# Node sums loaded in groups of seven blocks with the work on each group behind its load, and the next message product between carry and prefix operation

**Profile.** One profiled execution on the slowest core, in us unless ns is written; L12 is line 12 of the kernel. 1 busy time (PEld: TensorE's weight loads), 2 busy tenths in 40 slices (PEclk: granted clock), 3 DMA queues, 4 the chain that ended last, 5 costly groups with the idle time before them and its releaser, 6 DMA issues. The chain is left out here.

```text
span 7773.7 us, 151479 instructions
## 1 busy us (share of the span) xinstructions
PE 3649.7 (47%) x48110; PEld 2987.9 (38%) x48110; DVE 5641.1 (73%) x9242; ACT 1130.2 (15%) x1269; POOL 5068.3 (65%) x5224
## 2 busy tenths in 40 slices
PE   7967977766563000596755563000333333333331
PEld 7845656666463000465655453000222222222221
DVE  2868999999899995399999899995134444444442
ACT  0000000000003774000000003774011111111110
POOL 0057777788777402577776777776277777777775
PEclk9999976677887555558899896555555555555555
DMA  5034455788888974247765888995123333333332
GB/s 194 0 60 125 132 176 196 246 291 274 288 280 282 316 276 165 49 132 222 224 182 157 273 281 280 329 327 197 28 74 79 78 79 79 79 79 79 79 79 53
DMA packets 627958, 1324.58 MB, mean 170 GB/s; under 512 B 181951, under 2 KB 286949, under 8 KB 624667
## 3 DMA queue, kind: packets, MB, share of 16 engines
q1 hardware_dynamic: 342938, 910.93, 35.3%
q0 software_dynamic: 174048, 205.59, 13.3%
q10 hardware_dynamic: 110880, 207.04, 7.3%
HBM read 822.14 MB, written 500.89 MB: 170 GB/s over the span
## 5 line engine op out<-in xcount | busy, mean ns | idle before, releaser
L613 POOL DMA_INDIRECT got<-table,src_i x3232 | 3214.0, 994 | 1021.6 <-issue 984.8
L1621 POOL DMA_INDIRECT e_got<-b_table,e_index x1616 | 1525.3, 944 | 499.9 <-issue 400.8
L1658 DVE TENSOR_TENSOR e_pre<-e_a,e_got 128x256 f32<-128x256 f32 x404 | 172.7, 427 | 1098.0 <-DMA e_got<-b_table,e_index 1079.7
L1704 PE MATMUL e_tp<-ident,e_pre 128*128 128x128 f32 x808 | 277.4, 447 | 1143.1 <-DVE e_pre L1658 1143.1
L1075 PE MATMUL fp<-pp,x_t 128*128 128x98 bf16 x9696 | 540.0, 222 | 338.2 <-DVE x_t L1032 171.4
L1401 DVE TENSOR_TENSOR_SCAN s_run<-s_same,msg 128x1552 f32<-128x1552 bf16 x202 | 684.1, 3387 | 7.0
L1365 ACT ACTIVATE acc<-s_run 128x1552 f32<-128x1552 f32 x202 | 602.6, 2983 | 349.8 <-DVE s_run L1401 327.6
L1075 PEld LDWEIGHTS fp<-pp,x_t 128*128 128x128 bf16 x9696 | 508.5, 106 | 369.6 <-issue 193.4
L1704 PEld LDWEIGHTS e_tp<-ident,e_pre 128*128 128x128 f32 x808 | 117.0, 204 | 1217.7 <-issue 654.2
L1256 PE MATMUL segps<-ident,last 128*97 128x128 f32 x2 | 1.0, 501 | 1237.4 <-PEq L137 1237.4
L1713 PE MATMUL e_mp<-w_sb,e_hid 64*128 64x64 f32 x3232 | 452.5, 430 | 222.2 <-ACT e_hid L1730 161.7
(11 more groups left out here) (268 smaller groups left out, 7852.1 us busy)
## 6 DMA issues: line engine op xcount, KB each, us to landing
rows<-acc SPq DMA_DIRECT2D x202, 776.0 KB, 3.9
s_back<-flow SPq DMA_DIRECT2D x202, 528.0 KB
u_lo<-edge_hots SPq DMA_DIRECT2D x202, 512.0 KB
x_ti<-lane_hots SPq DMA_DIRECT2D x202, 512.0 KB
flow<-got ACTq DMA_DIRECT2D x138, 528.0 KB
got<-table,src_i POOLq DMA_INDIRECT x3232
row_starts<-zero ACTq DMA_DIRECT2D x202, 256.0 KB
edge_hots<-g_lo SPq DMA_DIRECT2D x101, 512.0 KB
```

The costliest lines, as they stand in the source:

```text
L613: pool.indirect_dma_start(got[:, r, t], None, table, bass.IndirectOffsetOnAxis(ap=src_i[:, b * BT + t:b * BT + t + 1], axis=0)).then_inc(g ...
L1621: pool.indirect_dma_start(got[:, u, t], None, b_table, bass.IndirectOffsetOnAxis(ap=index[:, u, t:t + 1], axis=0)).then_inc(gathered[u], 16)
```

**Old kernel.**

| what | value |
| --- | --- |
| time, median of 3 runs | 7781.74 us (7779.99 to 7786.81) |
| profiled execution: its time, its span | 7775.78 us, 7773.7 us |
| busy share of the span | VectorE 73%, GpSimd 65%, TensorE 47%, ScalarE 15% |
| messages, from the first prefix operation of layer 1 to the last of layer 2 | 2440.9 to 5370.6 us, 202 batches |
| `L1401`, prefix operation | 684.1 us in 202 operations, 3387 ns each |
| `L1390`, product with features | 247.4 us, 1225 ns each |
| `L1392`, product with attributes | 138.4 us, 685 ns each |
| `L1396`, carry | 77.2 us, 382 ns each |
| moved by DMA | 1324.58 MB, mean 170 GB/s |

**Reference program.**

```python
def _kgconv(x, src, dst, e, W, b, ai_w, ai_b, aj_w, aj_b, ew_w, ew_b):
    x = x @ W.T + b
    ...
    alpha = ex / (s[src] + 1e-16)            # one weight per edge
    msg = alpha * (x_j + e)
    out = jax.ops.segment_sum(msg, dst, num_segments=N_NODES)
    return jax.nn.relu(out)
...
e = r @ rel_w.T + rel_b                      # 32 attributes per edge to 64 features
x = _kgconv(feat, src, dst, e, ...)          # layer 1
x = jax.nn.relu(x)
x = _kgconv(x, src, dst, e, ...)             # layer 2
...
edge_messages = h @ W2 + b2                  # edge convolution
out = jax.ops.segment_max(edge_messages, dst, num_segments=x.shape[0])
...
x = x + _L1_gnn_ref(h, edge_index, ...)
```

**Modification.**

`node_rows` no longer has a block of its own: its loads stand in the block of the work that uses them, and every seven loads count on their own semaphore (`fetched[j]`). In `convolved` TensorE waits for the semaphore of its group before it turns that group. At the end of the kernel VectorE does its three operations for each group of seven blocks behind the group's load, and SyncE stores each group by itself; the last, partial block has its own store as before. In the messages the function `batch` is cut into four, `vectors` (`L1390`), `attributes` (`L1392`), `carry` and `prefix`, and the loop issues them as carry of batch b - 1, vectors of b, prefix of b - 1, attributes of b. The weights' copy to PSUM (`shares`) waits until the products before it are done. Loads and stores of the message batches, their ring of four and the work of ScalarE are as they were.

```diff
--- before.py
+++ after.py
@@ -1382,19 +1382,25 @@
                     for k in range(2):
                         dve.memset(same[:, k, :, 0:1], 0.0).then_inc(scanned, 1)
 
-                    def batch(b, r, turn, since):
-                        k = r % 2
+                    def vectors(b, r, turn, since):
                         dve.wait_ge(loaded[r], 32 * turn)
                         dve.wait_ge(scanned, b + 2)
-                        w = share[:, bass.ds(b * BT - since * BT, BT)]
-                        dve.tensor_tensor(msg[:, k, 0:D + 1].rearrange("p f t -> p t f"), back[:, r, :, 0:D + 1],
-                                          bcast(w, [P, BT, D + 1]), ALU.mult).then_inc(msg_ready, 1)
-                        dve.tensor_tensor(msg[:, k, D + 1:M].rearrange("p f t -> p t f"), att[:, r],
-                                          bcast(w, [P, BT, R]), ALU.mult).then_inc(msg_ready, 1)
+                        dve.tensor_tensor(msg[:, r % 2, 0:D + 1].rearrange("p f t -> p t f"), back[:, r, :, 0:D + 1],
+                                          bcast(share[:, bass.ds(b * BT - since * BT, BT)], [P, BT, D + 1]),
+                                          ALU.mult).then_inc(msg_ready, 1)
+
+                    def attributes(b, r, since):
+                        dve.tensor_tensor(msg[:, r % 2, D + 1:M].rearrange("p f t -> p t f"), att[:, r],
+                                          bcast(share[:, bass.ds(b * BT - since * BT, BT)], [P, BT, R]),
+                                          ALU.mult).then_inc(msg_ready, 1)
+
+                    def carry(b, k):
                         dve.wait_ge(msg_ready, b * 2 + 2)
                         dve.wait_ge(scanned, b + 3)
                         dve.scalar_tensor_tensor(msg[:, k, :, 0], run[:, 1 - k, :, BT - 1], cont[:, bass.ds(b * BT, 1)],
                                                  msg[:, k, :, 0], ALU.mult, ALU.add).then_inc(carried, 1)
+
+                    def prefix(b, k):
                         dve.wait_ge(carried, b + 1)
                         dve.wait_ge(same_ready, b + 1)
                         dve.wait_ge(copied, b + 1)
@@ -1406,27 +1412,34 @@
                         dve.wait_ge(share_ready, nth)
 
                     shares(0, 1, 1)
-                    batch(0, 0, 1, 0)
+                    vectors(0, 0, 1, 0)
+                    attributes(0, 0, 0)
                     for nth, low in enumerate(range(0, TURNS, 2 * RING)):
                         high = min(low + 2 * RING, TURNS)
+                        dve.wait_ge(msg_ready, 2 * (low * RING + 1))
                         shares(low * RING + 1, high * RING + 1, nth + 2)
                         with dve.Fori(low, high) as i:
                             for u in range(1, RING + 1):
-                                batch(i * RING + u, u % RING, i + (u // RING + 1), low * RING + 1)
+                                b, since = i * RING + u, low * RING + 1
+                                carry(i * RING + (u - 1), (u - 1) % 2)
+                                vectors(b, u % RING, i + (u // RING + 1), since)
+                                prefix(i * RING + (u - 1), (u - 1) % 2)
+                                attributes(b, u % RING, since)
+                    carry(NBATCH - 1, (NBATCH - 1) % 2)
+                    prefix(NBATCH - 1, (NBATCH - 1) % 2)
                     dve.wait_ge(scanned, NBATCH + 3)
                     dve.tensor_copy(last[:, :], run[:, (NBATCH - 1) % 2, :, BT - 1])
 
 
-        def node_rows(tag, source, dest):
-            with phase() as c:
-                fetched = lasting(f"r_fe{tag}")
-                with nc.Block() as block:
-                    @block.gpsimd
-                    def _(pool):
-                        for b in range(NB):
-                            pool.indirect_dma_start(dest[:, b], None, source, bass.IndirectOffsetOnAxis(
-                                ap=end_i[:, b:b + 1], axis=0)).then_inc(fetched, 16)
-                        pool.wait_ge(fetched, 16 * NB)
+        def node_rows(block, source, dest, fetched):
+
+            @block.gpsimd
+            def _(pool):
+                for b in range(NB):
+                    pool.indirect_dma_start(dest[:, b], None, source, bass.IndirectOffsetOnAxis(
+                        ap=end_i[:, b:b + 1], axis=0)).then_inc(fetched[b // 7], 16)
+                for j in range(NB // 7):
+                    pool.wait_ge(fetched[j], 16 * 7)
 
 
         def convolved(tag):
@@ -1435,9 +1448,11 @@
                 et = sb(f"et{tag}", [R + 1, 7 * P], F32, c)
                 tp = pb(f"ctp{tag}", [R + 1, 1024], F32, c)
                 ep = pb(f"cep{tag}", [P, 512], F32, c)
-                node_rows(tag, rows, agg)
+                fetched = [lasting(f"r_fe{tag}{j}") for j in range(NB // 7)]
                 turned, copied, e_ready, added = (sem(f"c_{n}{tag}") for n in ("tu", "co", "e", "ad"))
                 with nc.Block() as block:
+                    node_rows(block, rows, agg, fetched)
+
                     @block.vector
                     def _(dve):
                         for j in range(NB // 7):
@@ -1453,6 +1468,7 @@
                         for j in range(NB // 7):
                             if j:
                                 pe.wait_ge(copied, j)
+                            pe.wait_ge(fetched[j], 16 * 7)
                             for b7 in range(7):
                                 last = pe.transpose(tp[:, b7 * P:(b7 + 1) * P], agg[:, 7 * j + b7, D:M], ident[:, :])
                             last.then_inc(turned, 1)
@@ -1757,23 +1773,30 @@
 
         with phase() as c:
             agg = sb("f_agg", [P, NB, D], F32, c)
-            node_rows("m", peak_rows, agg)
+            fetched = [lasting(f"r_fem{j}") for j in range(NB // 7)]
             chain, done, stored = sem("f_chain"), sem("f_done"), sem("f_stored")
             with nc.Block() as block:
+                node_rows(block, peak_rows, agg, fetched)
+
                 @block.vector
                 def _(dve):
                     then = chained(dve, chain)
-                    then(dve.tensor_tensor(agg[:, :, :], agg[:, :, :], mid(b2_sb[:, :], [P, NB, D]), ALU.add))
-                    then(dve.tensor_tensor(agg[:, :, :], agg[:, :, :], bcast(has[:, :], [P, NB, D]), ALU.mult))
-                    dve.tensor_tensor(agg[:, :, :], agg[:, :, :], x_sb[:, :, :], ALU.add).then_inc(done, 1)
+                    for j in range(NB // 7):
+                        part = slice(7 * j, 7 * j + 7)
+                        dve.wait_ge(fetched[j], 16 * 7)
+                        then(dve.tensor_tensor(agg[:, part, :], agg[:, part, :], mid(b2_sb[:, :], [P, 7, D]), ALU.add))
+                        then(dve.tensor_tensor(agg[:, part, :], agg[:, part, :], bcast(has[:, part], [P, 7, D]), ALU.mult))
+                        dve.tensor_tensor(agg[:, part, :], agg[:, part, :], x_sb[:, part, :], ALU.add).then_inc(done, 1)
 
                 @block.sync
                 def _(sp):
-                    sp.wait_ge(done, 1)
                     full = N // P
-                    sp.dma_start(out[0:full * P, :].rearrange("(b p) f -> p b f", p=P), agg[:, 0:full]).then_inc(stored, 16)
+                    for j in range(NB // 7):
+                        sp.wait_ge(done, j + 1)
+                        high = min(7 * j + 7, full)
+                        sp.dma_start(out[7 * j * P:high * P, :].rearrange("(b p) f -> p b f", p=P), agg[:, 7 * j:high]).then_inc(stored, 16)
                     sp.dma_start(out[full * P:N, :], agg[0:N - full * P, full]).then_inc(stored, 16)
-                    sp.wait_ge(stored, 32)
+                    sp.wait_ge(stored, 16 * (NB // 7 + 1))
 
 
 def bass_col(ap):
```

**Predicted.** It took VectorE to bound the first layer's messages and POOL's gathers to end the second's. Node sums 78, end 15, messages 13, less 3, gave 103 us: from 7782 to 7679 us, range 7662 to 7700.

**Effect.** Change in run time: -1.4%.

The changed kernel takes 7675.32 us, median of 4 runs (7674.89 to 7680.11), against 7781.57 us before (4 runs): a ratio of 0.9864, 95% interval 0.9847 to 0.9881, 106 us less. The two profiled executions differ by a little less, 100.1 us (spans 7773.7 and 7673.6 us).

What follows compares the result with a forecast made beforehand.

Steps and rivals of the forecast that it cites:

- Node sums: Node sums of both layers: six rounds (35 us) and 4 us of block change fall behind the loads, 39 us a layer.
- The end: Kernel end, last load to second store: 5 to 6 us, then a store of about 3 us; some 15 us less.
- Messages in layer 1: First layer's message loop: carry's wait stays, its tail is covered, about 0.13 us a batch, 13 us over 101 batches.
- Messages in layer 2: Second layer's message stage, ended by POOL's gathers: gain lost, prefix operation stands behind the waiting product, some 3 us added.
- Transfers that no longer land in time: Message loads in both layers, strongest way to a slower kernel: 0.55 us a batch, 111 us, about 7800 us; slower 0.03.

**Why the prediction was right, and which of its terms were off.**

The prediction was 7679 us, the measured time 7675.32 us. That the two lie so close is in part luck: the gain at the end was put 4.3 us too small and that in layer 1's messages 3.3 us too large. The main cause of the 106 us is that the work on one group of node sums, and at the end that on the output, now runs behind the loads of the next group: with all else as changed and only this overlap taken away, the kernel took 7757.82 us, so 82.5 of the 106 us are the overlap's.

**Node sums, 39 us a layer: right, as a time and as a mechanism.** The prediction held that seven loads of 1.25 us take longer than a round of turning, copying, multiplying and adding (5.87 us), so that all rounds but the last disappear behind the loads, and that about 4 us more come from the dropped change of block. The time from the last load to the ReLU fell from 48.9 to 9.4 us in layer 1 and from 48.9 to 9.2 us in layer 2, 39.6 and 39.7 us. Without the overlap it was 44.6 us in layer 1: 4.3 us are the block's, 35.3 us the overlap's, and six rounds of 5.87 us are 35.2 us.

**The end, 15 us: mechanism right, size too small.** From the last load to the end of the span it was 27.6 us and is 8.3 us, 19.3 us less. Two terms were mis-sized. The last store before the change was counted by its row, 6.4 us, but the span ended 9.9 us after that row's start, so 3.5 us of the time before were left out; after the change the span ends 3.6 us after the last store's start, for which 3 us were allowed. And the work from the end of the last load's row to the start of that store, put at 5 to 6 us, took 3.8 us. Without the overlap the 27.6 us were still cut to 19.6 us, so 8.0 us come without it: 4.3 us from the dropped change of block, as VectorE's first operation then started 2.6 and not 6.8 us after the last load's start, and the other 3.7 us from the split into seven operations and stores. 11.3 us come from the overlap.

**Messages in layer 1, 13 us: mechanism right, what it costs elsewhere left out.** VectorE ends this stage, and the prediction held that carry's wait for the attribute product stays and that only carry's tail is covered, 0.13 us a batch. The wait did stay, 43.7 us in both layers together before and 43.2 us after. The prefix operation started 0.03 us after the end of the operation before it and now starts 0.09 us ahead of that end in the median, 12.6 us earlier in all over the 101 batches, as forecast. But the stage went only from 585.0 to 575.3 us, 9.7 us less (with the messages put back in their old order it took 585.2 us). The rest of the loop gave back about 3 us, which the sum had at nothing: the product with the features took 1.7 us longer in all (125.3 against 123.7 us), and carry started 2.5 us later in all, 1.9 us of it in four waits for the weights' copy (before, the product with the features waited 1.6 us for that copy); the other changes, of about 1 us and less and of either sign, come to 1.3 us less. Why that product became longer is not shown.

**Messages in layer 2, 3 us longer: right.** The stage went from 603.5 to 606.2 us. Its end is set by GpSimd's gathers, the last part of which runs during the stage, and the new order places the prefix operation of one batch behind the product that waits for the next batch's load, so one prefix operation of 3.38 us is left to do after the wait. From the last store of gathered rows to the end of the copy of the last sums it was 18.0 us, is 21.2 us, and was 18.1 us with the messages put back in their old order. That the gathers also swallow the gain was shown by taking 120 of them away, those of all but one row in the last eight batches: the two orders then took 585.3 and 578.1 us in layer 2, and the whole kernels lay 18.3 us apart.

**Transfers that no longer land in time: small.** The prediction named this as the way to a slower kernel, since a load now comes one batch closer to its use, and put 0.55 us a batch on it, a size that no row gave. With those 120 gathers taken away the new order waited 3.6 us for loads in layer 2, in six waits of at most 1.4 us, and the old order not at all; DMA was 95% to 97% busy in the new order up to the last 140 us of the stage. In layer 1, where DMA was 93% to 95% busy in the first 200 us before the change, neither the kernel before nor the changed one waited for a load.

**What to carry to other kernels.**

Where a stage first loads everything and then works through it in groups, compare the time of one group's loads with that of one group's work: if the loads take longer, all but the last group's work disappears behind them, and the gain is that many rounds (here 8.7 us of loads against 5.87 us of work, and six rounds, 35 us, in each layer). In a loop that interleaves two batches, ask what stands behind the instruction that waits for data: what is queued in order behind it comes after the wait, and at the end of a stage that data sets, that is added time, here 3.2 us. A gain in a stage that another engine ends is worth nothing until that engine's work is shorter, which a run with some of that work left out can show: here 7.2 us came out in layer 2 once 120 gathers were left out. And before a row of a store is taken as the time it costs, look at how long after it the span ends: here 9.9 us for a row of 6.4 us.

**What the runs showed of the hardware.**

In this loop an instruction of VectorE that waits for the one just before it started later than one that doesn't, by about 0.1 us at the one place where both cases were measured. Before the change the prefix operation, which waits for carry, started 0.03 us after carry's recorded end (2707.68 + 0.38 and 2708.09). After it the product that stands there, which does not wait for carry, started 0.07 us ahead of that end (2709.10 + 0.39 and 2709.42). Carry behind the attribute product that it waits for starts 0.22 us after that one's end in both kernels. The Trainium skill's page "VectorE: DVE Perf Modes", section "The DRAIN you can't avoid", says that eight copies took 13.88 us with a semaphore after each of them, and as long with one after the last alone. No run here repeats that case; in this loop, where an operation waits for the result of the one before it, putting an independent operation between carry and the prefix operation brought the median distance of two prefix operations in layer 1 from 5.76 to 5.64 us.

A gather's row on GpSimd ends before its data is there: the loads of the node sums are 0.94 us long in the rows and land 2.5 us after their start in the median (2.4 to 3.4 us after the change), and turning starts 2.7 us after the last one's start. The Trainium skill's page "Perfetto Trace Analysis", section "DMA Instruction — SWDGE (GPSIMD)", says the same, that the recorded end is that of descriptor generation and not of the movement; this case's trace agrees with it.
